# Moving the weight splits of the down projection on VectorE, and the order of its last products

**Profile.** One profiled execution on the slowest core, in us unless ns is written; L12 is line 12 of the kernel. 1 busy time (PEld: TensorE's weight loads), 2 busy tenths in 40 slices (PEclk: granted clock), 3 DMA queues, 4 the chain that ended last, 5 costly groups with the idle time before them and its releaser, 6 DMA issues.

```text
span 84.8 us, 1383 instructions; the slowest of 8 cores (83.9 to 84.8 us)
## 1 busy us (share of the span) xinstructions
PE 73.3 (86%) x482; PEld 55.5 (65%) x482; DVE 69.8 (82%) x164; ACT 52.5 (62%) x91; POOL 35.6 (42%) x48
## 2 busy tenths in 40 slices
PE   3981989999879999999998979999999999999300
PEld 1340979999679657675555457746888889999200
DVE  4656892979989899898999885799999979972990
ACT  6023653319999999999889458945991329208130
POOL 7960169420875448193596591000896000000000
PEclk9999999999999999999999999999999999999995
DMA  0989989999999999999700000000000000000003
GB/s 16 241 112 334 339 302 335 332 348 336 336 321 313 348 359 351 345 344 326 276 11 0 0 0 8 0 0 0 0 0 0 0 0 0 0 8 0 0 0 124
DMA packets 2742, 13.08 MB, mean 154 GB/s; under 512 B 304, under 2 KB 816, under 8 KB 1712
## 3 DMA queue, kind: packets, MB, share of 16 engines
q1 hardware_dynamic: 2592, 12.86, 47.4%
q10 hardware_dynamic: 144, 0.13, 0.4%
HBM read 12.73 MB, written 0.26 MB: 153 GB/s over the span
## 4 chain that ended last, share of the span: by engine, by line
PE 62%; DVE 18%; DMA 6%; ACT 6%; issue 3%; SPq 1%; DVEq 0%
PE ps L1059 18%; PE ps L816 7%; DMA x<-first 6%; PE ps L943 6%; PE ps L909 5%; PE ps L1075 5%; PE ps L967 5%; PE ps L989 4%; PE ps L811 3%; PE ps L859 3%; ACT probs L490 2%; PE ps L1018 2%; DVE kT L618 2%; DVE rope_sum L602 2%; PE ps L977 1%
## 5 line engine op out<-in xcount | busy, mean ns | idle before, releaser
L377 POOL TENSOR_TENSOR gul<-gu_raw,guh 128x256 fp32r<-128x256 f32 x24 | 19.9, 858 | 13.9 <-ACT guh L423 8.7
L490 ACT ACTIVATE probs<-ps 128x384 f32<-128x384 f32 (+1 forms) x24 | 11.5, 533 | 0.9 <-PE ps L943 0.2
L943 PE MATMUL ps<-qT,kT 128*128 128x256 f32 (+2 forms) x32 | 10.3, 385 | 0.0
L909 PE MATMUL ps<-kT,qT 128*128 128x512 f32 (+2 forms) x24 | 8.7, 387 | 0.8 <-ACT qT L437 0.7
L386 POOL TENSOR_TENSOR wdl<-wd_raw,wdh 128x256 fp32r<-128x256 f32 x4 | 5.4, 1371 | 8.4 <-DVE gate_scale L743 8.4
L859 PE MATMUL ps<-warm 128*128 128x512 bf16 x23 | 7.0, 451 | 1.3 <-POOL warm L338 1.3
L647 DVE TENSOR_REDUCE mx<-ps 128x1 f32<-128x384 f32 (+2 forms) x14 | 7.3, 553 | 0.7 <-PE ps L921 0.7
L1059 PE MATMUL ps<-gul,x2h 128*128 128x512 f32 (+1 forms) x24 | 6.9, 368 | 0.0
L394 ACT ACTIVATE sd<-mv,epsc 128x1 f32<-128x1 f32 x8 | 2.2, 291 | 7.2 <-DVE mv L564 7.2
L653 DVE CUSTOM_DVE_ANT_0 ps<-ps,mask_wide 128x512 f32<-128x512 f32 (+1 forms) x10 | 6.4, 690 | 0.2 <-PE ps L909 0.2
L423 ACT ACTIVATE guh<-gu_raw 128x1024 fp32r<-128x1024 f32 x6 | 6.4, 1070 | 0.0
(11 more groups left out here) (127 smaller groups left out, 189.5 us busy)
## 6 DMA issues: line engine op xcount, KB each, us to landing
gu_raw<-gu SPq DMA_DIRECT2D x4, 1024.0 KB, 15.8
wd_raw<-wd SPq DMA_DIRECT2D x1, 2816.0 KB, 16.3
gu_raw<-gu SPq DMA_DIRECT2D x1, 1408.0 KB, 25.7
x<-first SPq DMA_DIRECT2D x4, 256.0 KB, 5.6
wq<-wq SPq DMA_DIRECT2D x1, 1024.0 KB, 9.1
wo_raw<-wo SPq DMA_DIRECT2D x1, 1024.0 KB, 22.8
wk<-first SPq DMA_DIRECT2D x1, 256.0 KB, 5.6
own<-own SPq DMA_DIRECT2D x1, 256.0 KB, 9.7
```

What stands on the lines that cost most here:

```text
L377: ins = pool.tensor_tensor(lo[:, cols], raw[:, cols], hi[:, cols], ALU.subtract)
L490: act.activation(probs[half][:, 2 * pair + e, o:end], ps[:, S_BANK[n % len(S_BANK)], 0:end - o], ACT.Exp, scale=float(SCALE)).then_inc(exp ...
L909: ins = pe.matmul(blocks(max_bank(u), n * len(heads)).rearrange("p (e k) q -> p e k q", k=n), qT[:, j, qb * P:(qb + 1) * P], kT[:, j, head ...
L943: ins = pe.matmul(dst, kT[:, j, e, kb * P:(kb + 1) * P], src, start=(kb < TB - 1), stop=(j == CAPPED and kb == PARTS[part][-1]), skip_grou ...
```

**Starting point.**

| | before |
|---|---|
| time, median of 3 runs | 86.93 us |
| time of the profiled execution | 87.0 us |
| its span | 84.8 us |
| PE busy | 73.3 us (86%) |
| DVE busy | 69.8 us (82%) |
| ACT busy | 52.5 us (62%) |
| POOL busy | 35.6 us (42%) |
| share of PE, DVE in the chain that ended last | 62%, 18% |
| granted TensorE clock, mean of a core | 0.981 to 0.990 |

**Task.**

```python
# x: (2, 512, 512); 32 query heads, 8 key/value heads of 16; inner width of the feed-forward 1376
x = x + layernorm(attention(layernorm(x), Wq, Wk, Wv, Wo))     # rope, causal softmax
x = x + layernorm(ffn(layernorm(x), w_gate, w_up, w_down))

def ffn(x, w_gate, w_up, w_down):
    xf = x / 128.0
    gate, up = xf @ w_gate.T, xf @ w_up.T
    inter = silu(gate) * up
    inter_q = trunc(clip(inter * 128.0, -128.0, 127.0)).astype(int8)
    down = inter_q.astype(float32) @ w_down.T
    return trunc(clip(down * 128.0, -128.0, 127.0)).astype(int8)
```

**Modification.** On VectorE wd0's low part goes from ahead of the attention outputs to behind the late gate/up ones; wd3's cast goes from between the two halves of the attention outputs to behind the caps on the probabilities; wd2's low part goes from behind chunk 1 to behind chunk 2. GpSimd's low part of wd3 waits for wd0's low part instead of for gate_scale. In `last_down` TensorE takes, for each half, first all products with the high parts, then all with the low ones, and waits for the low parts of wd2 and wd3 only ahead of the first of these.

```diff
@@ -378,7 +378,7 @@
                 ins.then_inc(w_lo[name], 1)
 
             raw, hi, lo = weight("wd3")
-            pool.wait_ge(scale_ready, 1)
+            pool.wait_ge(w_lo["wd0"], 1)
             pool.wait_ge(w_hi["wd3"], 1)
             for blk in range(raw.shape[1]):
                 for o in range(0, D, PIECE):
@@ -696,10 +696,9 @@
             high("wd0")
             cap_probs(2)
             cap_probs(3)
-            low("wd0")
+            high("wd3")
             for half in range(2):
                 if half:
-                    high("wd3")
                     copy_oT(0, 1)
                 t4 = bank(O_BANK[half]).rearrange("p (b e d) -> p b e d", b=TB, d=2 * HD)
                 dve.wait_ge(pvt_psum, half + 1)
@@ -743,6 +742,7 @@
             dve.tensor_scalar(gate_scale[:, :], rstd[:, LN2:LN2 + 1], 1.0 / IN_SCALE, None, ALU.mult).then_inc(scale_ready, 1)
             for name in GU_LATE[1:]:
                 low(name)
+            low("wd0")
 
             def truncated(f, cols, v):
 
@@ -772,8 +772,9 @@
                     dve.wait_ge(dve_step, after)
                     dve.tensor_copy(q_int[:, CH0[c] + cols.start:CH0[c] + cols.stop],
                                     f["q"][:, cols]).then_inc(interq_ready, 1)
-                if c < len(WD_ALONG):
-                    low(WD_ALONG[c])
+                if c == 0:
+                    low("wd1")
+            low("wd2")
 
             dve.wait_ge(down_psum, 1)
             for i, cols in enumerate(WIDE):
@@ -1069,9 +1070,9 @@
                                     start=(i == 0), stop=True, skip_group_check=True)
                 ins.then_inc(qt2_psum, 1)
 
-            def down_product(i, half):
+            def down_product(i, half, weights):
                 m = BLOCKS[i][1]
-                for w in (wdh, wdl):
+                for w in weights:
                     ins = pe.matmul(ps[:, DN_BANK[half], 0:D // 2], qT2[0:m, i, :], w[0:m, i, WIDE[half]],
                                     start=(i == 0 and w is wdh), stop=(i == NBLK - 1 and w is wdl))
                 return ins
@@ -1083,16 +1084,21 @@
                     if i in WD_CUT:
                         pe.wait_ge(w_lo[f"wd{WD_CUT.index(i)}"], 1)
                     for half in range(2):
-                        down_product(i, half)
+                        down_product(i, half, (wdh, wdl))
 
             def last_down():
-                pe.wait_ge(w_lo["wd2"], 1)
-                pe.wait_ge(w_lo["wd3"], 1)
+                pe.wait_ge(w_hi["wd2"], 1)
+                pe.wait_ge(w_hi["wd3"], 1)
                 for half in range(2):
                     for i in range(LAST_DOWN, NBLK):
                         if half == 0 and i in BLK0:
                             pe.wait_ge(qt2_copied, BLK0.index(i) + 1)
-                        ins = down_product(i, half)
+                        down_product(i, half, (wdh,))
+                    if half == 0:
+                        pe.wait_ge(w_lo["wd2"], 1)
+                        pe.wait_ge(w_lo["wd3"], 1)
+                    for i in range(LAST_DOWN, NBLK):
+                        ins = down_product(i, half, (wdl,))
                     ins.then_inc(down_psum, 1)
 
             gate_up(0)
```

**Outcome.** The kernel needs nearly the same time, 0.38% more.

The changed kernel took 87.37 us, the one before 87.06 us (medians of 21 runs each); the ratio is 1.0038 with a 95% interval of 1.0021 to 1.0054, which is 0.18 to 0.47 us on 87.06. The ratio leaves out the few runs of each kernel in which some cores were slower at a lower granted clock. The profiled execution's span is 85.2 us.

What follows compares the result with a forecast made beforehand. TensorE was taken to set the end where the change acts. With at worst 0.3 us lost at chunk 1's transposes and 0 to 0.4 us at the tie, the sum was put at +0.15 us: 87.1 us, range 86.75 to 87.6.

Steps and rivals of the forecast that it cites:

- with the same kind of slowdown: VectorE's chunks 0 and 1, beside GpSimd's 5.36 us of wd3 work: they end 0.5 to 1.2 us later.
- at worst 0.3 us: Chunk 1's transposes, wanted at 73.37 us with over a microsecond of room: the most that late chunks could lose there.
- the tie in the last products: TensorE's last fourteen: the first product needing wd2's low part is reached at 77.36 us, that part ending about 77.3.
- wd2's low part ended where it was forecast: VectorE behind chunk 2: wd2's low part runs to about 77.3 us.
- term of 0 to 0.4 us: Last products: cost of a late VectorE and a weight load that can't run ahead of the wait, 0 to 0.4 us.
- attention gave nothing: Attention: the VectorE pieces moved out (wd0's low, wd3's cast) are not on the chain, so this brings nothing.
- wd0's low part ended at 64.8: VectorE behind the gate/up lows, which end near 63.0 us: wd0's low part, 1.76 us, ends near 64.8.
- Chunk 2 came 0.2 us sooner: VectorE's chunk 2 starts at 73.4 instead of 73.78 us; worth nothing, as TensorE has products until 76.05.

**Why the prediction was right in direction and range, and wrong in two steps.**

The prediction was 0.15 us more; it measured 0.33 (0.18 to 0.47) by the times and 0.29 by the trace. Its direction and range (86.75 to 87.6) held, two of its steps did not. The figures below count from the first gate product. The stretch is the time from there to VectorE's first step of the last stage: 19.93 us before, 20.22 after, alike within 0.04 us on a kernel's eight cores. The parts of the change were taken apart by that stretch, since the intervals of the timed ratios are wider than the parts.

- **The main cause: VectorE delivers chunk 1 too late.** The change puts wd0's low part, 1.75 us, on VectorE ahead of chunk 0, and GpSimd's low part of wd3 beside chunk 0. q_int of chunk 0 was ready at 10.96 instead of 9.05 us and that of chunk 1 at 15.29 instead of 14.02. TensorE wants it at 15.12 for its transposes; they started at 15.35. Two kernels with wd2's low part left out (TensorE multiplied with the high part again in its place), which differed only in where GpSimd's work lay, measured a stretch of 20.21 us (beside chunk 0) and 19.98 us (far ahead): 0.23 us for the lateness.
- **The step that failed: "with the same kind of slowdown" chunks 0 and 1 would end 0.5 to 1.2 us later.** They ended 1.91 and 1.27 us later. GpSimd was taken to stretch a VectorE instruction in proportion, as 0.88 to 1.43 us in the gate/up lows. In the rounding it stretched three instructions of 0.28 us to 0.82 or 0.83, each ending 0.75 us after the one before, which is one GpSimd piece (four took 2.99 us). What VectorE loses beside GpSimd didn't fall, it moved: 4.93 - 3.5 = 1.4 us in the gate/up lows before, 0.83 + 0.82 + 0.82 - 3 x 0.28 = 1.6 us in the rounding after. The bound "at worst 0.3 us" held, at 0.23. With GpSimd's work moved far ahead and wd0's low part left in its new place, q_int of chunk 0 was ready at 9.33 us and the transposes were on time.
- On the mode of waiting, the Trainium skill, in SBUF — State Buffer, section Who interferes with whom, says that a VectorE instruction in a two-port mode and a GpSimd instruction exclude each other for the whole instruction, whichever came first. The trace agrees on VectorE's side: the three roundings go at the pace of GpSimd's pieces, 0.75 us. That they run in such a mode is inferred from their time, 0.28 us from SBUF against 0.42 for the same operation and shape from PSUM. On GpSimd's side it shows less: the four pieces lost 0.2 us in all, 2.99 against 2.79. It also says that an instruction with at most one input in SBUF outside those modes is not held up; the products that read PSUM took 0.87 us beside GpSimd and 0.86 without it.
- **The second step that failed: the tie in the last products was no tie, but was hidden.** The change computes wd2's low part last, and the prediction let TensorE reach the first product that needs it, the tenth of the last fourteen, 0.06 us after that part is done. It counted from where the chain's piece begins; in the timeline before, the tenth product started at 77.21 us and not at 77.36. wd2's low part ended where it was forecast, near 77.3. With only wd2's low part and the new order put into the kernel before, the stretch grew from 19.93 to 20.18 us, and with the late transposes taken away from the changed kernel it was still 20.17; with wd2's low part left out as well it was 19.98. So this wait costs 0.19 us when TensorE is on time. With the whole change TensorE comes 0.23 us late and wd2's low part is ready: leaving it out gave 20.21, the same as with it. The delays of 0.23 and 0.19 us don't add; curing either alone gives back 0.05 us at most.
- **What the new order costs by itself is 0.06 us, and not at the wait that the prediction named.** With both delays gone the stretch was 19.98 against 19.93, and the fourteen products took 1.82 instead of 1.74 us. The prediction put a weight load that can't run ahead of the wait for the low parts into its term of 0 to 0.4 us. That load was not late: where wd2's low part was ready, products nine and ten, with this wait between them, were 0.12 us apart like the others. The gap, 0.20 us where it was 0.12, lies behind the seventh product. All high parts first means that chunk 2's first product comes seventh and not ninth, and its weight load then has to wait for ScalarE's copy of chunk 2's transposes: it started 0.05 us after the copy's end, where the old order had 0.20 us of room. This stands in all 48 core traces with the new order and in none of the 16 with the old one. No run moved this product alone, so the cause is read from the traces and not tried.
- Right: attention gave nothing. VectorE's reciprocal of the first head outputs still began when TensorE's transposes ended, at 48.45 instead of 48.40 us, after 1.15 us of idle time instead of 0.23. Right too: wd0's low part ended at 64.8. Chunk 2 came 0.2 us sooner, where 0.4 was forecast, and as forecast this was worth nothing.
- That the total still came within the range is in part luck. Nothing in the prediction said that the two delays would hide each other; added up, the three parts would have made 0.23 + 0.19 + 0.06 = 0.48 us.
- The parts hold each other up. The moves ahead of the chunks alone, with wd2's low part and the last products as before, made the kernel 1.8% slower (stretch 21.20 us), since wd2's low part then pushed chunk 2. With only GpSimd's wait put back to gate_scale in the changed kernel the stretch was 20.53, as GpSimd then stretched wd0's low part to 2.29 us.

**What to carry to other kernels.**

Where two engines hand work to and fro with a microsecond of room, count the room at each handover with all that was put ahead of it, beside whatever engine runs next to it: here 1.75 us was moved ahead of 1.1 us of room. The 1.4 us that the gate/up lows gained made it fit, as the run with GpSimd's work moved away shows; the 1.6 us lost in the rounding undid that. Price contention by instruction: a short one can lose a whole piece of the other engine, so cut the other engine's pieces, or lay them beside instructions that were seen not to wait. When an undone part gives nothing back, look for a second wait that took its place before calling the part harmless. When the order of products changes, look up for each input how long before its first use it is ready, also for those inputs that the change doesn't name.

**What the runs showed that I had not expected.**

- GpSimd was hardly slowed beside the rounding: four pieces took 2.99 us, against the 2.79 us that they took at 50.2 us, beside VectorE's reads of PSUM, in the kernel where they wait only for wd3's cast; beside the gate/up lows they took 5.36. VectorE paid nearly all of it, 0.28 to 0.83 us three times.
- A wait that has long been met cost TensorE nothing that the trace shows: with wd2's low part left out and wd3's done over 20 us earlier, the products on both sides of the wait were 0.12 us apart. The 0.07 us that the left half lost against the right one lie at another wait, the one for the copy of chunk 2's transposes.
- Starting GpSimd's wd3 work at 50.2 us cost the attention's end next to nothing: VectorE's low part beside it mostly took 1.27 to 1.29 instead of 1.23 us (1.56 on one core), and from VectorE's first reciprocal to the first gate product it was 9.69 us instead of 9.68.
